# Attention and a gated expert layer on one core: a reordered opening, and the last output blocks in tiles of 128 tokens

## The edit

All biases and rows are issued by SP, in a new order; GpSimd's two gate loads wait for key 3. Batches 2 to 7 are transposed one iteration later. The last two attention products are issued in two halves. The low parts of blocks 0 and 1 are made in other places, and the copy that loads the Silu table is ahead of the first product. The second set of x sums moves from GpSimd to VectorE, and its high parts to slots 0 and 1. In the tail VectorE signals after each batch, and each tile of 128 tokens has its own transposes, copy and store.

```diff
-            for b in range(B):
+            load_rows(xn[0][:, :, :], x, 0, x_loaded[0])
+            load_rows(kn[0][:, :, :], key, 0, k_loaded[0])
+            load_rows(xn[1][:, :, :], x, 1, x_loaded[1])
+            sp.wait_ge(stage_loaded, 16)
+            load_bias(sp, 0).then_inc(bias_loaded[0], 16)
+            load_rows(kn[1][:, :, :], key, 1, k_loaded[1])
+            load_bias(sp, 1).then_inc(bias_loaded[1], 16)
+            for b in range(2, B):
                 load_rows(xn[b][:, :, :], x, b, x_loaded[b])
                 load_rows(kn[b][:, :, :], key, b, k_loaded[b])
-                if b == 1:
-                    sp.wait_ge(stage_loaded, 16)
-                    for i in range(2):
-                        load_bias(sp, i).then_inc(first_bias_loaded[i], 16)
+                load_bias(sp, b).then_inc(bias_loaded[b], 16)
...
-            for k, half in enumerate((0, 1, 2, 3, 6, 7, 4, 5)):
-                sp.wait_ge(y_ready, k + 1)
+            for half in range(4):
+                sp.wait_ge(y_ready, half + 1)
                 sp.dma_start(rows[half], y[half]).then_inc(y_stored, 16)
-            sp.wait_ge(y_stored, 2 * NB * 16)
+            tiles = out.rearrange("b s d -> (b s) d").rearrange("(n p) d -> n p d", p=P)
+            for k, half in enumerate((6, 7, 4, 5)):
+                for t in range(2):
+                    sp.wait_ge(y_ready, 5 + 2 * k + t)
+                    sp.dma_start(tiles[2 * half + t], y[half][:, t, :]).then_inc(y_stored, 16)
+            sp.wait_ge(y_stored, 12 * 16)
...                                             # TensorE
             scores(0)
-            transpose_xk(2)
             for b in range(1, B - 1):
                 scores(b)
                 transpose_probs(b - 1)
-                if b + 2 < B:
-                    transpose_xk(b + 2)
+                transpose_xk(b + 1)
                 attend(b - 1)
...
             def beside_first_g(k):
                 if k == 1:
-                    attend(B - 2)
+                    attend(B - 2, (0,))
                 if k == 3:
+                    attend(B - 2, (1,))
                     transpose_probs(B - 1)
 
             def beside_first_u(k):
                 if k == 1:
-                    attend(B - 1)
+                    attend(B - 1, (0,))
+                if k == 3:
+                    attend(B - 1, (1,))
...
-            pe.wait_ge(down_taken, E * PAIRS * 2 + 3)
-            transpose_out(6, pb)
-            transpose_out(7, p7[0])
-            pe.wait_ge(down_taken, E * PAIRS * 2 + 4)
-            transpose_out(4, p7[1])
+            def transpose_tile(half, t, ps):
+
+                for d in range(DT):
+                    c = (2 * half + t) * P
+                    last = pe.transpose(ps[:, d * P:(d + 1) * P], acc[:, d, c:c + P], ident[:, :])
+                last.then_inc(out_T_done, 1)
+
+            taken = E * PAIRS * 2 + 2
+            pe.wait_ge(down_taken, taken + 1)
+            transpose_tile(6, 0, pb)
+            transpose_tile(6, 1, p7[0])
...
+            transpose_tile(5, 1, p7[0])
...                                             # ScalarE
                 if first and i == 2:
-                    x_high(1, (B11, B21, B22))
+                    x_sums_high(1, 0)
                 copy_q(t, 1)
-                if first and i == 2:
-                    x_sums_high(1, 0)
                 high(0, t)
-                copy_v(t, 1)
                 if first and i == 2:
                     x_sums_high(1, 1)
+                copy_v(t, 1)
+                if first and i < 2:
+                    x_high(1, ((B11, B21), (B22,))[i])
                 high(1, t)
                 high(2, t)
...
             exponentials(B - 1)
+            act.activation(table_probe[:, :], ident[:, 0:1], ACT.Silu)
             copy_p1(0, 0)
...
+                act.wait_ge(out_T_done, 5 + k)
+                act.copy(y[half][:, t, :], ps[:, 0:D]).then_inc(y_ready, 1)
...                                             # VectorE
-                last.then_inc(down_taken, 1)
+                    if each or j == BPB - 1:
+                        last.then_inc(down_taken, 1)
...
                 last_hidden(t - 1)
+                if first and i == 2:
+                    dve.wait_ge(w_ready, FP)
+                    x_sums(dve, 1)
...
+                if first and i == 2:
+                    x_low(1, (B11, B21, B22), 3)
                 hidden(0, t, pa[:, :], p2_done, t * 2 + 2)
                 if p is not None:
                     w_sums_low(dve, c, p)
                 if first and i == 2:
-                    x_low(1)
                     x_sums_low(1, 0)
...
                 residual(b - 1)
-            x_low(0)
+                if b == 5:
+                    x_low(0, (B11, B21), 2)
+            x_low(0, (B22,), 3)
+            x_sums_low(0, 0)
             maxima(B - 1)
-            x_sums_low(0, 0)
             x_sums_low(0, 1)
             normalise(B - 1)
+            sum_22(0, 0, g_tile(1))
             residual(B - 2)
-            sum_22(0, 0, g_tile(1))
             sum_21(0, 0, g_tile(3))
-            residual(B - 1)
             hidden(0, 0, pa[:, :], p2_done, 2)
             sum_22(0, 1, u_sum[0])
+            residual(B - 1)
...                                             # GpSimd
-            pool.wait_ge(stage_loaded, 16)
-            for b in range(2, B):
-                load_bias(pool, b).then_inc(bias_loaded, 16)
+            pool.wait_ge(k_loaded[3], 16)
...
-                if isinstance(e, int) and e == 0 and i == 2:
-                    pool.wait_ge(w_ready, FP)
-                    x_sums(pool, 1)
```

More of the change, by code:

```diff
@@ L122, in build @@
         stage_loaded = sem("stage_loaded")
-        first_bias_loaded = [sem(f"first_bias_loaded{i}") for i in range(2)]
-        bias_loaded = sem("bias_loaded")
+        bias_loaded = [sem(f"bias_loaded{i}") for i in range(B)]
         x_loaded = [sem(f"x_loaded{i}") for i in range(B)]
@@ L333, in transpose_probs, with attend @@
                 last.then_inc(probsT_done, 1)
[L335 to L340, removed]
+            def attend(b, ds=(0, 1)):
+                if 0 in ds:
+                    pe.wait_ge(probsT_copied, b + 1)
+                    if b:
+                        pe.wait_ge(x1_ready, b)
+                for d in ds:
                     for k in range(ST):
@@ L343, in attend @@
                                          probsT[:, k, :], start=(k == 0), stop=(k == ST - 1))
-                last.then_inc(attn_done, 1)
+                if DT - 1 in ds:
+                    last.then_inc(attn_done, 1)
             def product(ps, left, right, p, m, gu, begin):
@@ L495, in _ @@
             last_slot(E, QUADS - 1)
-            pe.wait_ge(down_taken, E * PAIRS * 2 + 3)
-            transpose_out(6, pb)
-            transpose_out(7, p7[0])
-            pe.wait_ge(down_taken, E * PAIRS * 2 + 4)
-            transpose_out(4, p7[1])
-            pe.wait_ge(y_ready, 4)
-            transpose_out(5, pa)
+            def transpose_tile(half, t, ps):
[7 more added lines that the diff above has]
+            transpose_tile(6, 1, p7[0])
+            pe.wait_ge(down_taken, taken + 2)
+            transpose_tile(7, 0, p7[1])
+            pe.wait_ge(y_ready, 4)
+            transpose_tile(7, 1, pa)
+            pe.wait_ge(down_taken, taken + 3)
+            transpose_tile(4, 0, down_ps[1][0])
+            transpose_tile(4, 1, down_ps[1][1])
+            pe.wait_ge(down_taken, taken + 4)
+            pe.wait_ge(y_ready, 5)
+            transpose_tile(5, 0, pb)
+            pe.wait_ge(y_ready, 6)
+            transpose_tile(5, 1, p7[0])
         @block.scalar
@@ L529, in x_high @@
             def x_high(m, rights):
+                act.wait_ge(x1_ready, (m + 1) * B // 2 if B11 not in rights or m else 2)
                 for r in rights:
@@ L629, in _ @@
             exponentials(0)
-            copy_xk(2)
             for b in range(1, B - 1):
                 copy_probsT(b - 1)
-                if b + 2 < B:
-                    copy_xk(b + 2)
+                copy_xk(b + 1)
                 exponentials(b)
@@ L640, in _ @@
                 if b == 4:
-                    act.wait_ge(x1_ready, 2)
                     x_high(0, (B11, B21))
                 if b == 5:
-                    act.wait_ge(x1_ready, 4)
                     x_high(0, (B22,))
@@ L677, in _ @@
             high(3, quad(E, QUADS - 1))
-            for k, (half, ps) in enumerate(((3, pa), (6, pb), (7, p7[0]), (4, p7[1]), (5, pa))):
-                copy_out(3 + k, half, ps)
+            copy_out(3, 3, pa)
+            for k, (half, t, ps) in enumerate(((6, 0, pb), (6, 1, p7[0]), (7, 0, p7[1]), (7, 1, pa),
+                                               (4, 0, down_ps[1][0]), (4, 1, down_ps[1][1]), (5, 0, pb), (5, 1, p7[0]))):
+                act.wait_ge(out_T_done, 5 + k)
+                act.copy(y[half][:, t, :], ps[:, 0:D]).then_inc(y_ready, 1)
         @block.vector
@@ L685, in queries @@
```

(13 more changed lines are left out.)

## The computation

```
B, S, D, F, E = 8, 256, 256, 1024, 8            # all float32
q    = x + embed[stage][..., None]              # one value per batch and token (256 tokens, 256 values in a row of embed)
p    = softmax(einsum('bsd,btd->bst', q, key))
x    = x + einsum('bst,btd->bsd', p, key)       # key is also the value
for each expert e:   o_e = (silu(x @ Wg[e]) * (x @ Wu[e])) @ Wd[e]
shared               = (silu(x @ Sg) * (x @ Su)) @ Sd
x    = x + (1 - sg) * sum_e gate[b, e] * o_e + sg * shared
```

## Baseline

| | |
|---|---|
| median of 3 runs | 1149.08 us |
| profiled execution | 1150.01 us, span 1148.3 us |
| TensorE busy | 1131.4 us (99%) |
| VectorE busy | 613.5 us (53%) |
| ScalarE busy | 701.4 us (61%) |
| GpSimd busy | 539.3 us (47%) |
| granted TensorE clock, mean | 0.999 |
| chain that ended last | TensorE 96% |

### Profiler output for the unedited kernel

The page is one execution under the profiler, slowest core; times in us unless marked ns, Lnnn a source line. Parts: engine busy times, 40 slices in busy tenths (PEclk is TensorE's granted clock), DMA queues, the critical chain, the costliest instruction groups (busy, mean ns, idle before and its releaser), DMA issues.

```text
span 1148.3 us, 15842 instructions
## 1 busy us (share of the span) xinstructions
PE 1131.4 (99%) x5028; PEld 934.2 (81%) x5028; DVE 613.5 (53%) x888; ACT 701.4 (61%) x1193; POOL 539.3 (47%) x463
## 2 busy tenths in 40 slices
PE   8899999999999999999999999999999999999998
PEld 7777788888888888888888888888888888888886
DVE  3755555554664556445545565455455555466434
ACT  4566576656665667566655666566656665666554
POOL 3566354535453445345534544354435453545333
PEclk9999999999999999999999999999999999999999
DMA  7010010101010010001000100010100010001001
GB/s 212 29 55 1 28 29 28 56 1 29 28 55 0 12 43 27 27 0 55 27 27 0 55 27 27 0 32 22 55 0 27 27 55 0 27 28 28 1 19 56
DMA packets 56158, 36.05 MB, mean 31 GB/s; under 512 B 3442, under 2 KB 55922, under 8 KB 56130
## 3 DMA queue, kind: packets, MB, share of 16 engines
q1 hardware_dynamic: 55776, 34.88, 10.3%
q0 software_dynamic: 352, 0.82, 0.4%
q10 hardware_dynamic: 2, 0.00, 0.0%
HBM read 33.59 MB, written 2.10 MB: 31 GB/s over the span
## 4 chain that ended last, share of the span: by engine, by line
PE 96%; DVE 1%; DMA 1%; ACT 1%; issue 1%; SPq 0%; ACTq 0%; DVEq 0%
PE bank L349 59%; PE bank L370 34%; PE bank L342 1%; DMA kn<-in_fside_BxSxS 1%; PE bank L323 1%; DVE xb_lo L717 0%; SPq L249 0%; DVE acc L763 0%; PE bank L331 0%; PE bank L415 0%; DVE probs L704 0%; PE bank L313 0%; DVE xb_lo L723 0%; DVE gate L750 0%; PE bank L305 0%
## 5 line engine op out<-in xcount | busy, mean ns | idle before, releaser
L858 POOL TENSOR_TENSOR h_lo<-gate,h_hi 128x512 fp32r<-128x512 f32 x288 | 408.9, 1441 | 559.2 <-ACT h_hi L586 559.2
L349 PE MATMUL bank<-xb_lo,uw_hi 128*128 128x512 f32 x1008 | 394.0, 391 | 6.3 <-ACT sums L574 1.9
L349 PE MATMUL bank<-xb_hi,uw_lo 128*128 128x512 f32 x1008 | 392.7, 390 | 0.0
L349 PE MATMUL bank<-xb_hi,uw_hi 128*128 128x512 f32 x1008 | 392.6, 389 | 0.0
L586 ACT CAST h_hi<-gate 128x512 fp32r<-128x512 f32 x288 | 178.4, 622 | 238.0 <-DVE gate L750 235.3
L349 PEld LDWEIGHTS bank<-xb_lo,uw_hi 128*128 128x128 f32 x1008 | 189.3, 188 | 49.5 <-issue 2.6
L370 PE MATMUL bank<-h_hi,dw_hi 128*128 128x512 f32 x576 | 224.5, 390 | 0.0
L370 PE MATMUL bank<-h_hi,dw_lo 128*128 128x512 f32 x576 | 224.1, 389 | 0.0
L349 PEld LDWEIGHTS bank<-xb_hi,uw_lo 128*128 128x128 f32 x1008 | 189.3, 188 | 39.5
L349 PEld LDWEIGHTS bank<-xb_hi,uw_hi 128*128 128x128 f32 x1008 | 189.4, 188 | 38.8
L370 PE MATMUL bank<-h_lo,dw_hi 128*128 128x512 f32 x576 | 177.3, 389 | 0.0
(11 more groups left out here) (74 smaller groups left out, 746.7 us busy)
## 6 DMA issues: line engine op xcount, KB each, us to landing
w_raw<-in_L_cond_Wg SPq DMA_DIRECT2D x64, 128.0 KB, 2.2
w_raw<-in_L_cond_Wu SPq DMA_DIRECT2D x64, 128.0 KB, 2.4
d_raw<-in_L_cond_Wd SPq DMA_DIRECT2D x32, 256.0 KB, 3.1
xn<-in_x SPq DMA_DIRECT2D x8, 256.0 KB, 7.7
kn<-in_fside_BxSxS SPq DMA_DIRECT2D x8, 256.0 KB, 8.3
w_raw<-in_L_cond_Sg SPq DMA_DIRECT2D x8, 128.0 KB, 2.3
w_raw<-in_L_cond_Su SPq DMA_DIRECT2D x8, 128.0 KB, 2.5
d_raw<-in_L_cond_Sd SPq DMA_DIRECT2D x4, 256.0 KB, 3.2
```

Of the source, the lines that this page charges most:

```text
L349: last = pe.matmul(ps[:, :], w[p][:, left, gu, :], a[m][:, right, :], start=(begin and k == 0), stop=(k == 2), skip_group_check=True)
L858: pool.tensor_tensor(h_lo[tile][:, :], g_tile(tile), h_hi[tile][:, :].bitcast(F32), ALU.subtract).then_inc(lo_done, 1)
```

## On the chip

Run time stayed within half a per cent, down by 0.4%.

The kernel after takes 1144.64 us (median of 7 runs, 1144.05 to 1145.24), the kernel before 1148.58 us in the same session (7 runs, 1147.57 to 1150.3): a ratio of 0.996, 95% interval 0.9945 to 0.9976, so 3.9 us faster. The profiled execution of after took 1144.64 us with a span of 1142.8 us; the profiled one of before (1150.01 us) lies at the slow end of its runs, so the two spans differ by 5.5 us and not by 3.9.

What follows compares the result with a forecast made beforehand. TensorE was taken to bound the kernel, so only its idle time could be won: 2.3 + 2.2 + 0.8 + 1.8 + 0.2 = 7.3, less 0.6, gives 6.7 us off 1149.08: 1142.4 us, range 1140 to 1146.

Steps and rivals of the forecast that it cites:

- The direction: Whole kernel: faster by over 0.2% at chance 0.90, within 0.2% at 0.08, slower at 0.02.
- the bound: Whole kernel: TensorE bounds it, busy 1131.4 of 1148.3 us, so only its idle time can be won back.
- The opening's gain: Opening, keys and first query: 2.3 of the first 3.4 us back, including a new 0.6 us wait for first probabilities.
- another 2.2 us up to the first expert product: End of attention: the 1.9 us wait behind late low parts and a maximum goes, with small waits 2.2 us.
- new small waits: Whole sum: 0.6 us taken off the 7.3 us of gains.
- strongest way to lose: Six iterations stall about 0.8 us each when GpSimd slows VectorE, store queue adds 1 us: 1149.5 us; no separate chance.
- The order of the transposes: Attention: batches 2 and 3 wanted one iteration later; 1.8 us between transposes and use is enough for copy and add.
- The Silu table: On the chain: the 1.28 us table load moves to idle time, 0.8 us back.
- Expert 0: Expert 0: 1.86 us wait at 115 us; VectorE's new sums and low parts fit its idle time, 1.8 us back.
- The tail: After the last matmul: last transposes and copies shrink some 0.5 us, eight stores cost more issuing, 0.2 us back.

## Review

### Why the kernel got faster, and why by less than predicted

**The main cause.** TensorE was busy 99% of the span and its records count 5028 matmuls in both kernels. What the change wins is waits of TensorE in the first 160 us, and a fall of its clock that came behind one of them. Leaving out the first wait for the identity matrix, the waits total 10.7 us before (8.3 in the first 70 us, 2.4 behind) and 7.1 us after (5.7 and 1.4); with 0.4 us in the tail that is 4.0 us. The clock took another 1.6 us from the profiled run of the kernel before, which together comes near the 5.5 us between the two profiles. The medians, 1148.58 and 1144.64 us, differ by 3.9 us, and this holds some clock too. Of 28 runs of the kernel before in another session, the 8 with a mean granted clock of 1.000 took 1147.33 us on average and the 7 with 0.997 took 1150.13; the kernel after took 1144.43 us in the 6 of its 7 runs with 1.000. An estimate from these: some 2.9 us of the gain are there at full clock, and about 1 us is clock.

The largest part lies at the end of attention, where VectorE made the low parts of x too late. With that part put back alone the kernel took 1147.43 us, 2.8 us above the kernel after; its two runs at a clock of 1.000 were 1.5 us above, so about half of this is the clock. The new loads and transposes together were worth about 1 us: without them the kernel took 1145.56 us, 0.9 us more by the medians and 1.8 by the ratios.

**The direction and the bound were right.** The prediction summed 6.7 us of recovered waits to 1142.4 us, range 1140 to 1146. The measured 1144.64 us lies in the range, but the gain was 3.9 us. Leaving the clock out, the two profiles show 2.0 us up to the first expert product, 0.7 from there to the first down product, 0.8 in the experts and 0.4 in the tail; the prediction had 3.9, 0.8, 1.8 and 0.2.

**The opening's gain came, and did not last: this step failed.** The prediction took 2.3 us from earlier keys and queries, and another 2.2 us up to the first expert product, in the belief that transposes just ahead of their use leave time enough. It then took off 0.6 us for new small waits; a wait of that size was already inside the 2.3, so it may have come off twice. The 2.3 came as forecast: waits of 3.4 us for keys and the first query became 0.4, and 0.7 more for the first probabilities. The 2.2 did not: the waits behind them, up to the first expert product, were 2.9 us before (0.37, 0.68 and 1.89) and 3.5 us after (1.23, 0.83, 0.76 and 0.68). The low parts of x cost 1.2 us less, and the rest cost 1.8 us more. So the first expert product came only 2.0 us earlier (47.72 against 49.70). With the load order alone the scores of batch 3 came 3.9 us earlier and the first product 2.2 us.

The gain is lost near 34 us. GpSimd starts on the first weight chunk when its last part has landed, at 25.1 us in the kernel after and 25.5 before. The load order moves this little: the five profiles with the new order have 25.1 to 25.6 us, the three with the old one 25.5 to 26.7. From there GpSimd works without a break until 33.9 us, and VectorE's normalisation beside it takes 2.26 us in place of 0.35. Moving one ScalarE copy out of the way removed a 1.23 us wait and gave nothing (1144.36 us), since TensorE then stood 2.19 us in front of the same normalisation. Cutting GpSimd's three subtractions to one column as well, which leaves out part of the computation, gave 1142.16 us, with the first product at 45.19 us. So attention caught up with the preparation of the weights. That GpSimd's work beside it is what holds attention is shown by this cut; that the landing of the chunk sets when the work starts is read from the trace, as no run loaded the weights earlier. The prediction had named such a slowdown by GpSimd, at 0.8 us in each iteration, as its strongest way to lose, and left only its 0.6 us for new small waits in the sum.

The Trainium skill, "SBUF — State Buffer", section "Who interferes with whom", says that a VectorE instruction in a mode that uses two ports shares a pair of them with GpSimd as a lock: whoever issues first has the pair for its whole instruction, and the other is blocked until then, and not slowed in proportion. The trace agrees: GpSimd's 2.80 us operation ends at 33.90 us, and the normalisation that began in its midst ends 0.15 us later. With the copy moved they end at 34.41 and 34.56 us, again 0.15 us apart. That the normalisation ran in such a mode is not shown by any run here.

**The order of the transposes had been counted as a help.** By itself it took 1149.98 us against 1148.37 us for the kernel before, ratio 1.0008 (0.9999 to 1.0018): it changed the wait for keys into waits for queries, 2.0 us, and the wait for the low parts of x grew from 1.9 to 2.5 us. The new load order alone gave 1.6 us.

**The Silu table: the size was near by luck, and the step failed.** The prediction took 0.8 us for moving the 1.28 us table load to idle time. It did not land in idle time: ScalarE is late with the last exponentials, and the load now stands in front of the copy that the next product waits for.

```profile
49.25 1.28 ACT L676 ACT_TABLE_LOAD   x1
50.55 0.20 ACT L676 ACTIVATE table_probe<-ident 128x1 f32<-128x1 f32 x1
50.65 0.58 ACT L589 COPY bank<-bank 128x512 f32<-128x512 f32 x1
```

TensorE waits 1.08 us for that copy. In the kernel before it had waited 0.93 us behind the load in its old place, and once more later:

```profile
58.49 0.50 PE L349 MATMUL bank<-xb_lo,uw_hi 128*128 128x512 f32 x1 [0.93 <-ACT sums L574]
66.62 0.50 PE L349 MATMUL bank<-xb_lo,uw_hi 128*128 128x512 f32 x1 [0.99 <-ACT sums L574]
```

So the move of the load, taken by itself, shows no gain in the waits. Still, from the first expert product to the first down product the kernel after takes 17.52 us, and the one with the load order alone 18.20 us at the same clock: 0.7 us are gained. What is gone is the second wait; in its place TensorE does half of an attention product (1.03 us). That this half is what filled it is read from the trace; neither it nor the load was tried apart.

**The clock was missing from the prediction.** Right behind its 1.89 us wait the profiled run of the kernel before ran at a granted clock of 0.54 and 0.61 in two stretches of 2 us, that is for much of them at 1.2 GHz, where the kernel after has 1.00. The same code at 1.00 (in the run with the load order alone) took 18.20 us for a stage that took 19.85 us here: 1.6 us. The runs bear it out. The kernel before spreads over 1146.03 to 1151.38 us (28 runs), and its longer times go with a lower mean clock (1150.13 us on average at 0.997, 1147.33 at 1.000); the kernel after, at 1.000 in six runs of seven, spreads over 1144.05 to 1145.24. Clock is not all of the spread, as the 8 runs at 1.000 alone lie between 1146.03 and 1148.89 us. The Trainium skill, "TensorE: Matmul & The Clock Gate", section "What's actually happening", has it that the array is throttled by default and activity releases it. The rows agree in this much: in the four profiles where the clock fell in these 160 us, each fall came right behind a wait of TensorE (1.87 to 2.49 us). The same waits did not always bring it: behind one of 1.89 us and two of 1.86 us the clock stayed at 1.00.

**Expert 0: the term was mis-sized, 1.8 predicted, 0.8 measured.** The 1.86 us wait at 115 us went; the one of 0.54 us behind it stayed, at 0.58. But the four sums that VectorE took over, counted at 0.7 us each, did not fit the idle 3.36 us:

```profile
96.55 1.78 DVE L199 TENSOR_TENSOR w_raw<-acc 128x512 f32<-128x512 f32 x1
98.25 1.77 DVE L200 TENSOR_TENSOR w_raw<-acc 128x512 f32<-128x512 f32 x1
99.94 0.68 DVE L202 TENSOR_TENSOR w_raw<-acc,w_raw 128x512 f32<-128x512 f32 x1
100.66 0.69 DVE L204 TENSOR_TENSOR w_raw<-acc,w_raw 128x512 f32<-128x512 f32 x1
```

```profile
94.78 4.69 POOL L889 TENSOR_TENSOR h_lo<-gate,h_hi 128x512 fp32r<-128x512 f32 x3 [1.28 <-ACT h_hi L615]
```

The first two ran beside GpSimd and took 2.5 times as long. The next sum that VectorE makes for TensorE came late, and TensorE waited 0.65 us for it, a new wait, and 0.15 us in the next slot. This part was not run apart; its worth is read from the time between the first down product and the start of VectorE's last eight pieces, 1070.82 us before and 1070.02 us after. It repeats: the run with only the new load order has 1070.85 us there, and the four others that have the new expert part have 1069.94 to 1070.04.

**The tail: 0.2 predicted, 0.4 measured.** VectorE's eight pieces take 3.23 us, as before (3.22). From their start to the end of the span it is 7.54 us in place of 7.93:

```profile
1136.84 2.82 ACT L708 COPY sums<-bank 128x256 f32<-128x256 f32 x8 [3.11 <-PE bank L512]
1137.23 3.79 SPq L295 DMA_DIRECT2D out<-sums  x8
```

Eight issues take 3.79 us, but they begin 1.97 us after VectorE's first piece, where the four of before began after 3.01 us and took 2.48. So the issues end 5.76 us instead of 5.49 us after it, and the span still ends earlier. Why the last store of half the size completes sooner was not tried.

### What to carry to other kernels

A gain at the front lasts only until the work catches up with the next stream; look for what starts from a transfer of its own (here the weights' preparation on GpSimd, from 25 to 34 us) and see whether it ends earlier too. Look at the clock of each run beside its time: a wait can cost more than its length, here 1.6 us. Idle time of an engine is no room for work at its solo speed while its neighbour is busy: take the duration from a row where both ran (1.8 us, not 0.7). And after removing a wait, look at the next wait on the same engine before counting the gain: here 1.23 us went and 0.83 became 2.19.

### What the runs showed of the hardware

- VectorE beside GpSimd: a 128x256 `TENSOR_SCALAR` of 0.35 us took 2.24 to 2.26 us, a 128x512 `TENSOR_TENSOR` of 0.69 us 1.46 to 1.80 us; with GpSimd's operations cut to 0.2 us the first was back at 0.35.
- TensorE's granted clock fell to 0.54 behind a wait of 1.89 us and to 0.50 behind waits of 2.19, 2.48 and 2.49 us, but stayed at 1.00 behind a 1.89 us wait of the same code in another run; a stage of 18.20 us became 19.84 and 19.85. Behind the wait at 115 us it fell to 0.50 in one run (1.87 us) and stayed at 1.00 in two (1.86 us).
- With the six bias broadcasts moved from GpSimd's queue to SP's and the gate loads held back, the median time from issue to landing of a 256 KB row load fell from 7.7 to 4.4 us (x) and from 8.3 to 4.8 us (keys), while the last transfer of the first weight chunk was in at nearly the same time (25.5 and 25.1 us). The order of the loads changed as well, so this is not the queue alone.
